# A bias table written once from SBUF and copied 128-fold from DRAM to DRAM

## What was changed

The table rows go to a small DRAM tensor once. Eight transfers, one for each pair of heads, then read that tensor with a stride of zero over 128 copies and write the table, DRAM to DRAM. One wait for all stores is replaced by waits ahead of the bias loads: the first for the copies of pair 0, the second for pair 1, the third for all the others.

```diff
     table = nc.dram_tensor("bias_table", (H, P * RW), F32).ap()
+    rows = nc.dram_tensor("bias_rows", (H, RW), F32).ap()
...
-        tab_out = sem("tab_out")
+        tab_out = [sem("tab_out0"), sem("tab_out1"), sem("tab_out_rest")]; rows_out = sem("rows_out")
...
                 sp.wait_ge(tab_made, 2)
-                for h in range(H):
-                    sp.dma_start(table[h:h + 1, :].rearrange("a (p u) -> a p u", p=P),
-                                 tab[h:h + 1, :].unsqueeze(1).broadcast_to([1, P, RW])).then_inc(tab_out, 16)
-                sp.wait_ge(tab_out, 16 * H)
+                sp.dma_start(rows[:, :], tab).then_inc(rows_out, 16)
+                sp.wait_ge(rows_out, 16)
+                for h in range(0, H, 2):
+                    sp.dma_start(table[h:h + 2, :].rearrange("a (p u) -> p a u", p=P),
+                                 bass.AP(rows.tensor, h * RW, [[0, P], [RW, 2], [1, RW]])).then_inc(tab_out[min(h // 2, 2)], 16)
...
                 if is_lead_in(b) and p == 5:
                     load_weights(KC + 2)
                     store_table()
+                if is_first(nb) and np_ < 3:
+                    sp.wait_ge(tab_out[np_], (16, 16, 16 * (PAIRS - 2))[np_])
                 if nb is not None:
                     load_bias(nb, np_)
                 if is_lead_in(b) and p in (6, 7):
                     load_weights(KC + p - 3)
```

## The program it belongs to

```python
def rel_pos_bias(n, w0, b0, g0, w1, b1, g1, w2, b2, dtype):
    pos = jnp.arange(-n + 1, n, dtype=dtype)[:, None]
    h = jax.nn.silu(ln(pos @ w0 + b0, g0))
    h = jax.nn.silu(ln(h @ w1 + b1, g1))
    h = h @ w2 + b2
    i = jnp.arange(n)
    idx = i[:, None] - i[None, :] + n - 1
    bias = h[idx]
    return jnp.transpose(bias, (2, 0, 1))
...
xn = ln(x, g_norm)
q = l2norm(...) * q_scale          # 16 heads of 64
k = l2norm(...) * k_scale          # one head, a null key in front
sim = jnp.einsum('bhid,bjd->bhij', q, k) * SCALE
sim = sim + attn_bias              # the bias above, and the null bias
...                                # causal mask, softmax
out = jnp.einsum('bhij,bjd->bhid', attn, v)
return ln(out @ Wout, g_out)       # x is added to it
```

## Where the time went without the edit

| | before |
|---|---|
| median of the timed runs | 1388.64 us |
| span of the profiled execution | 1389.2 us |
| TensorE busy | 1026.0 us (74%) |
| VectorE busy | 831.0 us (60%) |
| ScalarE busy | 603.5 us (43%) |
| GpSimd busy | 648.7 us (47%) |
| DMA queue of SyncE, share of 16 engines | 26.1% |
| table stores: count, size, median from issue to landing | 16 of 320 KB, 37.9 us |
| bias loads: count, size, median from issue to landing | 64 of 512 KB, 3.6 us |
| chain that ended last: share of the table stores' issue line | 11% |

### Profiler output for the unedited kernel

How to read it: one execution, slowest core, us unless ns; L and a number is a source line. 1 busy time by engine, 2 the same in 40 slices (tenths; PEclk the granted TensorE clock), 3 DMA queues, 4 the chain that set the end, 5 groups by cost and what they waited for, 6 DMA issues and landing times.

```text
span 1389.2 us, 22329 instructions
## 1 busy us (share of the span) xinstructions
PE 1026.0 (74%) x5984; PEld 708.6 (51%) x5984; DVE 831.0 (60%) x2182; ACT 603.5 (43%) x1657; POOL 648.7 (47%) x1255
## 2 busy tenths in 40 slices
PE   1480000087989798989888889888988898889887
PEld 1250000045657565656665656565656575657556
DVE  6631000058675867586747775777566856685773
ACT  4230000046563655265525562556255625563670
POOL 4320000046563656265626564656455636563671
PEclk9795555569999999999998999999989999999999
DMA  4139988711112111211121111211121122112111
GB/s 155 40 23 27 29 31 34 67 61 47 31 62 67 56 32 62 79 46 32 62 78 47 32 52 50 85 32 54 50 75 39 31 69 62 56 31 69 54 46 46
DMA packets 39102, 72.89 MB, mean 52 GB/s; under 512 B 4904, under 2 KB 5424, under 8 KB 38960
## 3 DMA queue, kind: packets, MB, share of 16 engines
q1 hardware_dynamic: 38960, 71.20, 26.1%
HBM read 57.56 MB, written 13.63 MB: 51 GB/s over the span
## 4 chain that ended last, share of the span: by engine, by line
PE 38%; issue 15%; DVE 14%; POOL 13%; SPq 11%; ACT 4%; DMA 3%; DVEq 1%; POOLq 0%; ACTq 0%
PE ps_g L655 11%; SPq L436 11%; PE ps_g L546 8%; POOL pr L932 7%; PE ps_o L633 4%; PE ps_pt L618 4%; PE ps_s L608 3%; DVE pr L1177 3%; PE ps_s L609 2%; POOL rq L862 2%; DMA bias_table<-pr 2%; DVE qss L1109 2%; ACT qsq L786 2%; ACT pr L819 1%; PE ps_qt L597 1%
## 5 line engine op out<-in xcount | busy, mean ns | idle before, releaser
L819 ACT ACTIVATE pr<-pr,mn 128x512 f32<-128x512 f32 (+3 forms) x512 | 283.9, 555 | 292.5 <-DVE mn L1177 291.4
L932 POOL TENSOR_TENSOR pr<-pr,rr 128x128 f32<-128x128 f32 (+3 forms) x512 | 364.7, 744 | 0.0
L1177 DVE CUSTOM_DVE_ANT_0 pr<-ps_s,tb,nsn 128x512 f32<-128x512 f32 (+3 forms) x512 | 269.6, 546 | 137.1 <-PE ps_s L609 129.7
L608 PE MATMUL ps_s<-ka,qa 128*128 128x512 f16 (+3 forms) x512 | 164.8, 322 | 115.1 <-DVE mn L1177 88.8
L618 PE MATMUL ps_pt<-ident,pr 128*128 128x128 f32 x1280 | 206.5, 289 | 14.1 <-DVE pts L1222 9.9
L618 PEld LDWEIGHTS ps_pt<-ident,pr 128*128 128x128 f32 x1280 | 159.0, 150 | 33.6 <-issue 19.6
L862 POOL TENSOR_TENSOR rq<-qssg,half 128x8 f32<-128x8 f32 x64 | 106.8, 1669 | 139.0 <-DVE qssg L1112 139.0
L609 PE MATMUL ps_s<-kb,qb 65*128 65x512 f16 (+3 forms) x512 | 164.4, 321 | 0.0
L633 PE MATMUL ps_o<-pts,v 128*64 128x512 f32 (+3 forms) x1024 | 163.8, 452 | 0.0
L608 PEld LDWEIGHTS ps_s<-ka,qa 128*128 128x128 f16 x512 | 51.3, 100 | 207.1 <-DVE mn L1177 133.5
L842 ACT ACTIVATE pts<-ps_pt 128x512 f32<-128x512 f32 x192 | 112.2, 584 | 99.4 <-PE ps_o L633 96.6
(11 more groups left out here) (146 smaller groups left out, 1710.7 us busy)
## 6 DMA issues: line engine op xcount, KB each, us to landing
tb<-bias_table SPq DMA_DIRECT2D x64, 512.0 KB, 3.6
xs<-x SPq DMA_DIRECT2D x32, 256.0 KB, 4.3
res<-x SPq DMA_DIRECT2D x32, 256.0 KB, 3.3
out<-res SPq DMA_DIRECT2D x32, 256.0 KB, 2.0
bias_table<-pr SPq DMA_DIRECT2D x16, 320.0 KB, 37.9
pts<-L_cond_Wq SPq DMA_DIRECT2D x4, 512.0 KB, 5.6
pts<-L_cond_Wout SPq DMA_DIRECT2D x4, 512.0 KB, 4.1
qn<-L_cond_w SPq DMA_DIRECT2D x1, 1024.0 KB, 10.8
```

Of the source, the lines that this page charges most:

```text
L608: pe.matmul(o, qa[p % 2][:, h, rows], ka[:, 0:S_N[t]], start=True, stop=False)
L819: act.activation(e, e, ACT.Exp, bias=mn[:, s, t:t + 1], scale=-1.0, accum_out=rs[:, s, t:t + 1]).then_inc(exp_done, 1)
L932: m = pool.tensor_tensor(e, e, rr[:, s, t:t + 1].broadcast_to([P, S_N[t]]), ALU.mult)
L1177: dve.tensor_tensor_reduce(pr[:, s, S_AT[t]:S_AT[t] + S_N[t]], ps_s[i % 2][:, 0:S_N[t]], tb[p % 2][:, h, off:off + S_N[t]], 1.0, nsn[:, t, ...
```

## On the chip

The edit saved 11.5% of the run time.

The changed kernel takes 1228.57 us, the median of four runs (1227.48 to 1229.84), against 1388.06 us for the kernel before in the same session. The ratio is 0.8847, 95% interval 0.8834 to 0.886: 159.5 us faster. The forecast was 1244 us, with a range of 1224 to 1270 us.

A forecast was written before the change was run, and what follows sets the result against it. One DMA queue was taken as the bound: table stores at 29 GB/s. First bias load at 91.7 + 3 + 26 = 121 us instead of 272.19, some 150 us earlier, less 5: 1388.6 - 145 gives 1244 us, range 1224 to 1270 us.

The forecast's parts named there:

- The whole gap on the path: Between first table store and first bias load: all 180.5 us lie on the path that sets the end; later batches unchanged.
- Many reads of one DRAM row are not slow: Parameter rows at kernel start, read 128 times from one 2 KB DRAM row, go at 200 to 400 GB/s with weight loads.
- The strongest way to the other side: Table copies: sixteen engines reading the same 5 KB of DRAM held to 29 GB/s, 181 us, about 1392 us; slower 0.02.
- The rate of the copies: DRAM-to-DRAM table copies: some 200 GB/s, so 5.24 MB take about 26 us.
- the small store: Table rows sent once from SBUF to DRAM ahead of the copies: with its wait, about 3 us added.
- 5 us taken off for work hidden in the gap and for the clock: Projections and normalisation hidden in the gap, and a possibly lower TensorE clock after it, cover 5 us of the gain.
- The waits pair by pair gain little: Ahead of the bias loads: little gain, since the first load joins the queue behind copies already issued; no size given.

## Looking back

### Why the prediction was right, and where its sum was off

**The main cause.** Reading one SBUF partition 128 times held the table stores to 29 GB/s, 5.24 MB in 180.5 us, and TensorE waited 165.9 us for an output-weight block queued behind them. With the copies made from DRAM that wait is 6.3 us and the kernel 159.5 us faster (ratio 0.8847). With the source alone changed, the sixteen stores and the one wait kept, the ratio is 0.8849 (0.8809 to 0.8888): the source is the whole of it.

**The whole gap on the path: right.** The prediction put the whole gap in the queue, 180.5 us, on the path that sets the end. The matmul that the weight block held back starts 159.7 us earlier, counted from the first table transfer, and the medians differ by 159.5 us. From that matmul on, the engines do the same work in 1107.2 us, against 1111.9 us before.

**Many reads of one DRAM row are not slow: right.** The prediction took this from parameter rows that are read 128 times at the start of the kernel, where the queue moves 200 to 400 GB/s with the weight loads among them. With the source alone changed, all copies were issued and landed in 20.2 us, 259 GB/s. In the changed kernel the queue moves 283 GB/s between 96 and 116 us, copies and loads together. The strongest way to the other side, that many readers of one DRAM row are held to 29 GB/s again and the kernel takes 1392 us, did not come about.

**The rate of the copies: too low.** The prediction halved the rate of a load, to 200 GB/s, because a copy reads and writes DRAM. It put the copies at 26 us and the small store at 3 us, 29 us until the first bias load; the 3 us were a guess without a row behind it. With the source alone changed this took 113.43 - 91.53 = 21.9 us, 1.7 us of it for the small store. Then 0.5 us to the issue of the weight block and 4.6 us to its landing, as measured before, would have given 34 us from the table's first transfer to the matmul; the changed kernel has 26.0 us. This is 8 us of the 14.5 us that the gain exceeded its forecast of 145 us by. The 5 us taken off (below) and 1.5 us lost in rounding (272.2 - 120.7 is 151.5 us and went in as 150) make up the rest, so the forecast of the gain lay low by three small steps that all point one way.

**5 us taken off for work hidden in the gap and for the clock: not there.** No row gave this figure. The work that had run inside the gap still fits, since TensorE waits 6.3 us for the weight block at the end of it. In the 20 us from the released matmul on, the granted clock averages 0.76 of full speed (2.4 GHz), against 0.67 before, when TensorE had stood idle for 165.9 us; to the end of the span it averages 0.96 against 0.95. So the shorter gap does not lower the clock; nothing had to be taken off.

**The waits pair by pair gain little: right.** With those waits alone, the stores still from SBUF, the ratio is 0.9988 (0.996 to 1.0015). SyncE is held in the issue of the stores for 160.45 us, and the first load then stands behind what is left of them. On top of the new source, the waits and the eight larger transfers together bring the weight block's matmul from 118.64 - 91.53 = 27.1 us to 26.0 us behind the first table transfer, about 1 us, in one profile of each. The reason given was that the first load joins the queue behind copies already issued, and so it is: with the waits it is issued 7.3 us behind the first table transfer and takes 17.3 us to land; with the one wait it is issued 21.9 us behind it and lands in at most 5.6 us.

**Why one partition gives 29 GB/s.** The same 5.24 MB in the same 2,560-byte pieces was stored straight from SBUF in one transfer of all sixteen rows, after a detour through DRAM that put the rows on other partitions. From neighbouring partitions 0 to 15 it moved 99 GB/s, and with the rows on partitions 0, 8, ... 120 it moved 198 GB/s; the kernel took 1268.97 and 1242.3 us in these two, against 1390.73 us for the kernel before in that session. Pieces, detour and destination are the same, so the rate follows from which partitions are read. The kernel before, whose stores read one partition after the other, runs at a steady 27 GB/s and faster only where they step from partition 3 to 4, from 7 to 8 and from 11 to 12, which is why its mean is 29. Read as separate paths out of SBUF, each shared by four neighbours, this is 27 GB/s for the one and 25 GB/s for each of four and of eight. The Trainium skill states this mapping in SBUF — State Buffer, section on the DMA port swizzle: four neighbouring partitions share a port, partitions 0 to 15 reach four ports, and by its formula these sixteen spread ones reach eight. The traces agree with 27, 99 and 198 GB/s where the page's asymptotes are about 27, 109 and 218. With the rule in hand the rate of the old stores is read at once as one port's worth.

**What is left.** A second set of copies lengthened the wait for the weight block from 6.3 to 22.8 us and the kernel by some 11 us, with about 5 us of uncertainty; whether the whole 16.5 us of the wait shows in the time is open. The copies therefore still set the start of the first batch, but no more than 6.3 us are to be had at this wait of TensorE.

### What to carry to other kernels

When a transfer runs far below what the same queue moves elsewhere in the trace, look at which partitions it reads before looking at its size or its waits: here a broadcast from one partition ran at 29 GB/s, and 40 KB sent once to DRAM and copied from there took 22 us in place of 180. Splitting a wait helps only if the queue behind it is not itself the limit; here the issue of the stores held SyncE for 160 us, and a later load on the same queue did not overtake them. Price such a gap by the wait of the engine at its end (165.9 us here), and check that the work behind it keeps its pace.

### What the runs showed that was not expected

- Copies from DRAM to DRAM that each read one row of 2,560 bytes 128 times ran above half the 400 GB/s of the fastest loads at the start of the kernel: 259 GB/s for sixteen of them, issue and landing included. The Trainium skill, DMA: Bandwidth & Descriptors, section on latency and other measured facts, in its row on HBM row pitch, has 207 and 214 GB/s for copies of large tiles between HBM tensors at the two row pitches that it finds fastest, and down to 97 GB/s at others; the copies here, of another shape, were faster.
- The rate of a store from SBUF can be doubled by moving its rows to other partitions, 99 to 198 GB/s. The kernel gains from it (1242.3 against 1390.73 us) although two more small transfers stand ahead of the store (1.6 and 2.0 us to land).
- The old store's own trace already held the answer: its rate rose at a quarter, a half and three quarters of the bytes, where the stores pass from one group of four partitions to the next.
